# The opening of a grouped-norm and convolution kernel: first stacks copied in three row pieces, later loads and stores

**Profiler page.** The page is one execution under the profiler, slowest core; times in us unless marked ns, Lnnn a source line. Parts: engine busy times, 40 slices in busy tenths (PEclk is TensorE's granted clock), DMA queues, the critical chain, the costliest instruction groups (busy, mean ns, idle before and its releaser), DMA issues.

```text
span 224.3 us, 9687 instructions; the slowest of 8 cores (222.8 to 224.3 us)
## 1 busy us (share of the span) xinstructions
PE 203.2 (91%) x4127; PEld 169.9 (76%) x4127; DVE 173.8 (77%) x406; ACT 161.0 (72%) x254; POOL 136.6 (61%) x172
## 2 busy tenths in 40 slices
PE   0088999899996999999999999999999999999992
PEld 0044599679994799977899867959999879997670
DVE  3778898999989488798796979888978865546453
ACT  7255998979887587887796978878788888532230
POOL 9925886686867539585767757594857576620000
PEclk9999999999999999999999999999999999999999
DMA  7899999999999997999999999999999939495225
GB/s 172 235 313 319 314 317 352 362 334 313 323 390 341 334 313 272 308 332 368 328 375 278 410 313 403 327 368 305 350 354 332 369 142 355 151 347 225 96 117 172
DMA packets 30714, 68.02 MB, mean 303 GB/s; under 512 B 6736, under 2 KB 20560, under 8 KB 30672
## 3 DMA queue, kind: packets, MB, share of 16 engines
q1 hardware_dynamic: 24288, 55.26, 72.7%
q0 software_dynamic: 6240, 11.99, 15.4%
q10 hardware_dynamic: 144, 0.17, 0.3%
HBM read 19.05 MB, written 18.87 MB: 169 GB/s over the span
## 4 chain that ended last, share of the span: by engine, by line
PE 77%; DVE 8%; ACT 7%; DMA 3%; issue 2%; SPq 1%; DVEq 0%; ACTq 0%
PE y_ps L748 56%; PE out_ps L761 19%; ACT split L450 3%; DMA images<-x 3%; DVE piece_stats L539 3%; ACT xn_piece L444 2%; ACT y_sb L466 2%; DVE images L637 1%; DVE y_sb L630 1%; PE stat_ps L780 1%; PE stat_ps L772 1%; DVE split L622 1%; SPq L314 1%; DVE chan_stats L543 0%; DVE newton L571 0%
## 5 line engine op out<-in xcount | busy, mean ns | idle before, releaser
L748 PE MATMUL y_ps<-stacked,conv_w 128*32 128x480 f16 (+1 forms) x2880 | 179.7, 361 | 2.8 <-issue 2.8
L748 PEld LDWEIGHTS y_ps<-stacked,conv_w 128*32 128x32 f16 x2880 | 132.4, 96 | 22.4 <-issue 4.5
L392 POOL TENSOR_TENSOR split<-xn_piece,split 128x480 f16<-128x480 f32 (+1 forms) x75 | 76.8, 1035 | 50.6 <-ACT split L450 48.8
L761 PE MATMUL out_ps<-y_sb,mix_w 128*32 128x480 f16 (+1 forms) x960 | 86.0, 358 | 0.1
L466 ACT ACTIVATE y_sb<-y_ps,y_scale 128x480 f16<-128x480 f32 (+1 forms) x80 | 51.4, 642 | 42.1 <-PE y_ps L748 41.9
L630 DVE SCALAR_TENSOR_TENSOR y_sb<-y_ps,y_scale,y_sb 128x480 f16<-128x480 f32 (+1 forms) x80 | 54.8, 686 | 25.0 <-ACT y_sb L466 24.5
L450 ACT ACTIVATE split<-images,norm_bias,norm_scale 128x480 f16<-128x480 f32 (+1 forms) x80 | 60.2, 761 | 2.8 <-DVE norm_bias L581 2.8
L539 DVE BATCH_NORM_STATS2 piece_stats<-images 128x6 f32<-128x480 f32 (+1 forms) x80 | 49.6, 631 | 10.3 <-DMA images<-x 10.3
L444 ACT ACTIVATE xn_piece<-images,norm_bias,norm_scale 128x480 f32<-128x480 f32 (+1 forms) x71 | 54.0, 761 | 3.7 <-DVE norm_bias L581 3.6
L761 PEld LDWEIGHTS out_ps<-y_sb,mix_w 128*32 128x32 f16 x960 | 50.4, 96 | 6.5 <-DVE images L637 0.6
L637 DVE SCALAR_TENSOR_TENSOR images<-out_ps,images 128x480 f32<-128x480 f32 (+1 forms) x80 | 50.0, 628 | 0.0
(11 more groups left out here) (40 smaller groups left out, 49.9 us busy)
## 6 DMA issues: line engine op xcount, KB each, us to landing
out<-images SPq DMA_DIRECT2D x49, 240.0 KB, 6.2
stacked<-split SPq DMA_DIRECT2D x39, 299.8 KB, 4.5
stacked<-split POOLq DMA_DIRECT2D x78, 149.9 KB, 5.3
images<-x SPq DMA_DIRECT2D x48, 240.0 KB, 6.7
images<-x SPq DMA_DIRECT2D x16, 432.0 KB, 6.4
out<-images SPq DMA_DIRECT2D x15, 432.0 KB, 7.1
stacked<-split SPq DMA_DIRECT2D x9, 375.0 KB, 4.5
stacked<-split SPq DMA_DIRECT2D x9, 224.5 KB, 4.4
```

The costliest lines, as they stand in the source:

```text
L392: nc.gpsimd.tensor_tensor(rows(split[:, m % NR, 1, :], at, ROWS[c]), xn(t).rearrange("p (r w) -> p r w", w=HW), rows(split[:, m % NR, 0, : ...
L748: mm = nc.tensor.matmul(y_ps[WIDE * j:WIDE * (j + 1), t % YR, 0:ROWS[c] * HW], conv_w16[:, j, k, :], rows(stacked[:, m % ER, j, :], BASE + ...
L761: mm = nc.tensor.matmul(out_ps[own, t % OR, 0:n], mix_w16[:, w, own], y_sb[:, t % YS, y, 0:n], start=(k == 0), stop=(k == 2))
```

**Starting point.**

| what | value |
|---|---|
| time, median of 3 | 225.66 us (225.64 to 226.91) |
| the profiled execution's own time | 226.12 us |
| its span, slowest core (core 3) | 224.3 us |
| spans of the other cores | 222.8 to 223.4 us |
| PE busy, whole span | 203.2 us (91%) |
| DVE, ACT, POOL busy | 173.8, 161.0, 136.6 us |
| PE busy in 22 to 34 us, 34 to 50 us, 150 to 200 us | 11.52 of 12, 15.21 of 16, 50.00 of 50 us |
| DMA share in 34 to 50 us, 66 to 70 us | 1.00, 1.04 |
| first three stack copies issued (image 0, chunks 0 to 2) | 16.45 to 18.46 us |
| next three (image 0, chunks 3 and 4) | 19.44 to 21.66 us |
| piecewise stack copies, median from issue to landing | 4.4 to 4.5 us |

**Reference program.**

```python
def _gn(v, G=32, eps=1e-5):                 # group norm, 4 channels a group
    g = v.reshape(B_, G, C_ // G, H_, W_)
    m, s = mean(g, (2, 3, 4)), var(g, (2, 3, 4))
    return ((g - m) / sqrt(s + eps)).reshape(v.shape)

# x: 128 x 128 x 48 x 48, float32; 32 centre channels and 4 lines of 24
yc = dwconv(xc, cen_tensor)                 # 3x3, depthwise
yh, yv, yd1, yd2 = dwconv of the four lines # 5 taps: row, column, two diagonals
out_cen = cen2cen@yc + par2cen@(yh + yv) + dia2cen@(yd1 + yd2)
out_dirs = [cen2dir@yc + dir2dir@t for t in (yh, yv, yd1, yd2)]
x + concatenate([out_cen] + out_dirs)       # the convolutions act on _gn(x)
```

**Patch.** The stacks of images 0 and 1 are copied in three row pieces (chunks 0 and 1; 2; 3 and 4) and the loads of images 3 and 4 are interleaved with them. The 31 unused matmuls become 22, all ahead of `means(1)`; the first convolution follows directly, and `variances(1)` goes into its middle. `means(2)` moves from the middle of step 1 to behind step 2, `variances(2)` from the middle of step 2 to that of step 3. ScalarE does `y_hi(1)` and `deviation(2)` ahead of the high parts of image 1's last two chunks. VectorE normalises chunks 0 and 1 before it takes their low parts, and has `scale_and_bias(2)` ahead of its loop. Loads of images 6 and 7 come at later steps, stores of images 0 to 5 by 5, 5, 4, 3, 2 and 1 steps later. Two tables that say how far normalising and statistics are ahead get other entries.

```diff
+LATE_STORE = [10, 10, 9, 8, 7, 6]
-NORMALISED = [10, 10, 10, 12, 13, 15, 15, 17, 19, 20, 20, 22, 23, 24]
+NORMALISED = [10, 10, 10, 10, 12, 13, 15, 15, 17, 19, 20, 20, 22, 24]
-MEASURED = [15, 16, 17, 19, 20, 21, 22, 24, 25, 27, 28, 29]
+MEASURED = [15, 16, 16, 17, 19, 20, 21, 22, 24, 25, 27, 28]
-EARLY_LOADS = {6: [6, 7, 8, 9], 7: [10, 11, 12, 13]}
+EARLY_LOADS = {}                       # steps 8 to 11 and 13 to 16
-WARM_UP = (24, 3, 4)
+WARM_UP = 22
-HALVES = [(0, 2), (3, NCH - 1)]
+FIRST_PIECES = [[(0, 1), (2, 2), (3, NCH - 1)], [(0, 1), (2, 2), (3, NCH - 1)], [(0, 2), (3, NCH - 1)]]
 ...
-            for q in (0, 1):
-                load(3, q)
+            load(3, 0)
             for copy in range(COPIES):
                 stack_first(0, copy, 0)
+            load(3, 1)
+            for copy in range(COPIES):
+                stack_first(0, copy, 1)
             load(3, 2)
             for copy in range(COPIES):
-                stack_first(0, copy, 1)
+                stack_first(0, copy, 2)
 ...
-                        if t == NCH * m + QUARTERS[q][1] + STORE_LAG:
+                        if t == NCH * m + QUARTERS[q][1] + (LATE_STORE[m] if m < len(LATE_STORE) else STORE_LAG):
                             store(m, q)
 ...
             normalised_chunk(7).then_inc(second_xn_made, 1)
             y_hi(0)
+            y_hi(1)
+            deviation(2)
             for t in range(NCH + 3, 2 * NCH):
                 high_part(t)
-            y_hi(1)
-            deviation(2)
 ...
             for t in range(2):
                 first_normalise(t)
+            for t in range(2):
                 first_low_part(t)
 ...
             y_lo(0)
+            y_lo(1)
+            scale_and_bias(2)
 ...
-                    if c in (0, 2):
-                        pe.wait_ge(first_stacked[m][c // 2], 16 * COPIES)
+                    for h, (first, last) in enumerate(FIRST_PIECES[m]):
+                        if (c == 0 and first <= 1) or (c > 0 and first == c + 1):
+                            pe.wait_ge(first_stacked[m][h], 16 * COPIES)
 ...
             def middle_statistics(t):
-                if t == 1:
-                    means(2)
-                if t == 2:
+                if t == 0:
+                    variances(1)
+                if t == 3:
                     variances(2)
 ...
             def late_statistics(t):
+                if t == 2:
+                    means(2)
 ...
-            warm_up(WARM_UP[0])
+            warm_up(WARM_UP)
             means(1)
-            warm_up(WARM_UP[1])
-            variances(1)
-            warm_up(WARM_UP[2])
             pe.wait_ge(weights_made, TILES)
```

More of the change, by code:

```diff
@@ L192, in build @@
         stack_loaded = [sem(f"stack_loaded{s}") for s in range(ER)]
-        first_stacked = [[sem(f"first_stacked{m}_{h}") for h in range(2)] for m in range(HALVED)]
+        first_stacked = [[sem(f"first_stacked{m}_{h}") for h in range(len(FIRST_PIECES[m]))] for m in range(HALVED)]
         rest_loaded = [sem(f"rest_loaded{s}") for s in range(ER)]
@@ L229, in wait_stacked @@
             if m < HALVED:
-                for h in range(2):
+                for h in range(len(FIRST_PIECES[m])):
                     eng.wait_ge(first_stacked[m][h], 16 * COPIES)
@@ L298, in stack_first @@
             def stack_first(m, copy, h):
-                first, last = HALVES[h]
+                first, last = FIRST_PIECES[m][h]
                 sp.wait_ge(stack_zeroed[m], ZEROED[m])
@@ L329, in _ @@
                 stack_first(1, copy, 0)
-            for q in (2, 3):
-                load(4, q)
+            load(4, 2)
             for copy in range(COPIES):
                 stack_first(1, copy, 1)
+            load(4, 3)
+            for copy in range(COPIES):
+                stack_first(1, copy, 2)
             for q in (0, 1):
@@ L361, in _ @@
             for s in range(XR):
-                for q in range(len(QUARTERS)):
+                for q in reversed(range(len(QUARTERS))):
                     own = [m for m in range(s, B, XR) if m < B - 1]
@@ L715, in _ @@
                 chain(t, 1)
-                if t == 1:
-                    scale_and_bias(2)
                 for i in range(measured(t), measured(t + 1)):
@@ L720, in _ @@
                 chain(t, 2)
-                if t > 0:
+                if t > 1:
                     y_lo(t)
```

**Forecast.** TensorE was taken to bound the kernel from the first convolution on, so only its idle time counts. Terms of +0.5, -0.8 and -0.8 gave -1.1 us, hence 224.6 us, range 222.2 to 226.9.

**Outcome.** The edit cost 1.8% of the run time.

The changed kernel takes 230.50 us (median of 4, 229.66 to 231.48) where the kernel before takes 225.65 us (median of 4). The ratio is 1.0182, 95% interval 1.0133 to 1.0231: it is slower. The profiled execution took 231.48 us; its spans by core run from 222.3 to 229.7 us, where those of the profiled execution before lay between 222.8 and 224.3. The busiest engine does the same work in both; what grew is its idle time, and for some microseconds the time of its matmuls.

The account below looks back on a forecast made before the run.

Parts of the forecast that it names:

- The sooner first convolution: Opening: the first convolution can start 1.4 us sooner; steps 1 and 2 wait for row pieces, perhaps 0.8 us is kept.
- ScalarE behind image 2's variances: Step 3: ScalarE waits for these variances, high parts start near 30 instead of 26.18 us, last piece near 38.4 us.
- the +0.5 of the sum: At step 7, which began at 37.95 us before: TensorE level or 0.5 us behind, counted as 0.5 us lost.
- strongest way to slower: ScalarE's late start carries into images 2 and 3, and bunched stores meet image 4's stack: 227.5 us.
- The later means of image 4: Means stand one step later, removing TensorE's 0.80 us wait for statistics at 43.33 us.
- Fewer transfers ahead of 58 us: Fewer loads and stores leave DMA engines less behind: 0.8 us off the slowest core's 2.1 us wait.
- the slowest core's 2.1 us wait: On the slowest core one convolution waits 2.1 us; other cores end about 1 us sooner.
- +0.5 - 0.8 - 0.8 = -1.1 us: Whole kernel: 0.5 us lost by step 7, 0.8 gained at image 4's means, 0.8 from fewer transfers; likeliest 224.6 us.

**Why the prediction was wrong.**

The main cause of the slower kernel is its new opening: statistics, tables, row pieces and warm-up, and among them most of all the later places of image 2's statistics. Alone in the kernel before, these later places cost 0.74% (228.15 us, the only single part whose interval is clear of 1), and with them put back the changed kernel stood at a ratio of 1.0097 instead of 1.0182. The later loads and stores are not the cause by themselves: with the old transfers put back into the changed kernel it still took 230.93 us (1.0209), and the late transfers alone, in the kernel before, gave 226.45 us (1.0027). The two tables alone gave 1.0039 and the row pieces 1.0034, both with intervals that reach 1. With the longer warm-up put back, the changed kernel took 229.50 us, 1.0 us less.

The four excesses, 0.74, 0.39, 0.34 and 0.27%, add to 1.74% beside a measured 1.82%. With intervals of 0.4% on each, and with the warm-up not among them, that is no proof that the parts add, and the traces show that two of them interact: ahead of the first step of image 3 TensorE waits 2.42 us on core 0 with the new tables and the old transfers, and 0.68 us with both new.

Point by point:

- **The sooner first convolution.** Forecast: it starts 1.4 us sooner and 0.8 us of that is kept through waits for the row pieces. The start was right: 21.0 instead of 22.3 us, median of the cores. Nothing was kept: step 3 begins at 30.3 instead of 28.6 us. The last pieces of image 0 were forecast near 26 us; step 2, which waits for them, begins at 26.7 to 28.5 us, with 1.25 to 3.28 us of idle ahead of it. And a second cost was not in the sum at all. TensorE's granted clock fell: on core 0, after 1.47 and 0.79 us of idle, it was 0.57 in 22 to 26 us, a mean of 2.4 GHz and its lower level of 1.2 GHz, and 56 matmuls took 4.74 us. Six of eight cores show a fall in 22 to 34 us, none of before does, and with the longer warm-up put back none does. The Trainium skill, "TensorE: Matmul & The Clock Gate", Part 1, says that the clock has these two levels and that idling drops it to the lower one. The trace agrees on six cores; cores 3 and 4 idled 1.76 and 1.25 us ahead of step 2 and kept 1.00.
- **ScalarE behind image 2's variances: the step that failed.** Forecast: the high parts of image 1's last chunks start near 30 us, its last piece comes near 38.4 us, and TensorE is level or 0.5 us behind at step 7; that is the +0.5 of the sum. The wait was seen rightly and ended at 31.44 us on core 0. Its reach was mis-sized: step 7 is 2.5 us behind (40.68 against 38.19), of which 1.7 us stood at step 3 already by the point above, and step 13 3.4 us (57.27 against 53.90). I followed the delay to the next stack copy and not along ScalarE's and VectorE's own queue. There image 3's bias comes at 43.49 instead of 38.23 us, and its stack and TensorE's waits for statistics follow. Half of these 5.3 us is not ScalarE's wait but the two tables, for which the sum had no cost: image 2's statistics moved alone put that bias at 40.66 us, the tables alone at 40.99. With the statistics moved alone step 13 began at 57.5 us; with them and the tables moved back in the changed kernel, at 54.9 us. The prediction called this carry-over its strongest way to slower and gave it 227.5 us, so the mechanism was named but held unlikely and too small.
- **The later means of image 4.** Forecast: one step later they remove the 0.80 us wait. It grew to 1.49 us on core 0, at 48.51 us. The table that moves the product also moves VectorE's step ahead of it, so nothing is gained: with the tables alone the wait was 1.00 us, at 46.01 us.
- **Fewer transfers ahead of 58 us.** Forecast: 0.8 us off the slowest core's 2.1 us wait. That term has the right sign: with the late transfers alone step 20 begins 1.5 us sooner (70.5 against 71.9). It was not a gain, as the statistics of later images then wait 10.5 us in all for their loads (3.5 before, the same core), and by step 79 the lead is gone.

The sum was +0.5 - 0.8 - 0.8 = -1.1 us. Measured in its terms, on the starts of steps: +2.5 for the +0.5 at step 7, which is +3.4 at step 13; no gain at the means; 0.8 of gain between steps 13 and 20 that is given back. At step 79 it is +3.3 us, and 4.85 us in the median time. The slowest of eight cores makes the rest: core 0 of the profiled execution was 2.2 us late at step 20, 7.0 us at step 42 and 6.7 us at step 79. The spans of its cores differ by 7.4 us, 4.2 to 5.3 in the three other executions; in the profiled execution of before by 1.5 us, though in others of that kernel by up to 5.3.

What stays open: how the 1.8% divides between the chain of statistics and the rest of the opening. With statistics and tables both moved back the kernel took 229.13 us (1.0140), an interval that overlaps both the changed kernel's and the 1.0097 of the statistics moved back alone, although step 13 begins within 1.0 us of before. Why single cores lose several microseconds behind step 20 is open too. On core 0 it falls where statistics wait for the later loads (10.7 us in 62 to 130 us), but with the old transfers put back the same core waits 3.2 us ahead of image 3 instead, so late loads may cost something once the opening is late. What the low clock costs alone was not isolated, since the matmuls that kept it up took the time it gave back, and that kernel lost more behind step 20 (232.90 us). VectorE's new order for chunks 0 and 1, and the shorter warm-up in the kernel before, were never tried alone.

**What to carry to other kernels.**

When a wait is put into the queue of an engine that has little slack, follow it along that engine's queue to the next images and not only to the next consumer: with image 2's statistics moved alone, 2.20 us of idle on ScalarE at 27 us became 3.6 us at step 13. A start brought forward is worth something only if the second and third piece come in time too; look at the issue order of the queue, piece by piece. And before filler work ahead of a matmul stream is cut, ask what TensorE does in the gap, because a wait there can lower the clock of the real work behind it (0.57 of full over 4 us here). A table that sets when statistics are taken also sets when everything behind them can start: follow it to the last step of its chain.

**What the runs showed of the hardware that was not expected.**

- On core 0 TensorE idled 1.47 and 0.79 us, with the eight small products of image 1's means between, and then showed a granted clock of 0.57 in 22 to 26 us. Cores 3 and 4, with the same program, kept 1.00, so the cores of one program came apart by microseconds in the opening (step 3 between 28.7 and 31.8 us).
- With image 2's statistics moved alone, all cores had been at 1.00 and TensorE then idled about 2.1 us ahead of image 4's means at 45.4 to 47.5 us. Four cores (1, 3, 4, 7) fell to 0.57 to 0.62 in 46 to 50 us, the four others kept 1.00 behind the same wait.
- DMA engines with a share of 1.00 were less of a bound than they looked: with 0.82 in 46 to 60 us, and the missing transfers made up later, the time rose by only 0.27% (interval -0.06 to +0.59%). This was in the kernel before, whose opening is on time.
